# Router sums moved back in VectorE's round, and four overwritten matmuls ahead of the memory read

**Trace summary.** One profiled execution on the slowest core, in us unless ns is written; L12 is line 12 of the kernel. 1 busy time (PEld: TensorE's weight loads), 2 busy tenths in 40 slices (PEclk: granted clock), 3 DMA queues, 4 the chain that ended last, 5 costly groups with the idle time before them and its releaser, 6 DMA issues. The chain is left out here.

```text
span 1662.6 us, 31706 instructions
## 1 busy us (share of the span) xinstructions
PE 1502.7 (90%) x8951; PEld 1324.1 (80%) x8951; DVE 1325.5 (80%) x3470; ACT 1113.1 (67%) x2593; POOL 1047.5 (63%) x1161
## 2 busy tenths in 40 slices
PE   5799999999999999999999998699679999999994
PEld 4678888888888788888888887588579999999993
DVE  7788888888888788888888887377668998899882
ACT  3687887887887787887877878332156666666661
POOL 6568878878878878878878867546513222322321
PEclk9799999999999999999999999855589999999997
DMA  4000000000000000000000000112368878887775
GB/s 172 1 14 20 2 14 20 2 14 20 1 14 21 3 14 20 1 14 20 1 14 2 1 1 1 41 64 75 101 224 223 234 226 220 226 238 216 198 181 133
DMA packets 62033, 124.98 MB, mean 75 GB/s; under 512 B 20942, under 2 KB 21070, under 8 KB 61792
## 3 DMA queue, kind: packets, MB, share of 16 engines
q1 hardware_dynamic: 51408, 102.24, 19.4%
q0 software_dynamic: 10304, 20.59, 6.6%
q10 hardware_dynamic: 144, 0.07, 0.0%
HBM read 106.08 MB, written 24.71 MB: 79 GB/s over the span
## 5 line engine op out<-in xcount | busy, mean ns | idle before, releaser
L546 POOL TENSOR_SCALAR probs<-probs,row_inv 128x512 f32<-128x512 f32 (+3 forms) x512 | 302.0, 607 | 15.0 <-DVE row_inv L441 15.0
L313 ACT ACTIVATE probs<-probs,neg_max 128x512 f32<-128x512 f32 (+3 forms) x512 | 281.7, 552 | 28.3 <-DVE neg_max L434 25.3
L434 DVE CUSTOM_DVE_ANT_0 probs<-bank,causal 128x512 f32<-128x512 f32 (+3 forms) x512 | 220.7, 485 | 54.9 <-PE bank L208 53.9
L1246 POOL DMA_INDIRECT acc<-ctx_raw,idx x46 | 74.5, 1620 | 294.9 <-ACT ctx_raw L1399 280.6
L218 PE MATMUL bank<-ident,probs 128*128 128x128 f32 x1280 | 185.0, 275 | 60.0 <-DVE pt_lo L422 56.0
L422 DVE TENSOR_TENSOR pt_lo<-bank,pt_hi 128x512 fp32r<-128x512 f32 (+1 forms) x384 | 216.4, 591 | 26.3 <-ACT pt_hi L306 26.3
L218 PEld LDWEIGHTS bank<-ident,probs 128*128 128x128 f32 x1280 | 149.6, 141 | 96.5 <-DVE pt_lo L422 59.1
L537 POOL TENSOR_TENSOR rot<-rot,sin 128x512 f32<-128x512 f32 (+1 forms) x96 | 123.5, 1287 | 156.6 <-DVE rot L453 152.1
L1327 PE MATMUL bank<-xt_hi,gu_hi 128*128 128x256 f32 x736 | 208.6, 283 | 2.0 <-DVE xt_lo L422 1.5
L1327 PE MATMUL bank<-xt_hi,gu_lo 128*128 128x256 f32 x736 | 206.8, 281 | 0.0
L1327 PE MATMUL bank<-xt_lo,gu_hi 128*128 128x256 f32 x736 | 206.7, 281 | 0.0
(11 more groups left out here) (203 smaller groups left out, 4115.9 us busy)
## 6 DMA issues: line engine op xcount, KB each, us to landing
gu_raw<-in_gate_up SPq DMA_DIRECT2D x92, 512.0 KB, 4.4
dn_raw<-in_down SPq DMA_DIRECT2D x92, 256.0 KB, 3.7
w_raw<-in_wqkv SPq DMA_DIRECT2D x8, 768.0 KB, 4.4
w_raw<-in_wo_rows SPq DMA_DIRECT2D x8, 512.0 KB, 3.5
h_rows<-ln_h SPq DMA_DIRECT2D x16, 256.0 KB, 2.0
acc<-x_res SPq DMA_DIRECT2D x4, 1024.0 KB, 4.9
x_res<-in_x SPq DMA_DIRECT2D x3, 1024.0 KB, 11.2
ctx_raw<-in_ctx SPq DMA_DIRECT2D x2, 512.0 KB, 6.3
```

The costliest lines, as they stand in the source:

```text
L313: nc.scalar.activation(row, row, ACT.Exp, bias=neg_max[:, hb, i:i + 1], scale=-1.0, accum_out=row_sum[:, hb, i:i + 1]).then_inc(s["exp_don ...
L434: nc.vector.tensor_tensor_reduce(out=probs[:, hb, P_AT[i]:P_AT[i] + (i + 1) * P], in0=S_BANK[k][:, at:at + (i + 1) * P], in1=causal[:, (QB ...
L546: nc.gpsimd.tensor_scalar(row, row, row_inv[:, hb, i:i + 1], 0.0, ALU.mult, ALU.add).then_inc(s["pnorm_done"], 1)
```

**Timings so far.**

- median of 3 runs: 1660.87 us (1659.72 to 1661.71)
- the profiled execution: time / span: 1664.38 / 1662.6 us
- PE busy: 1502.7 us (90%)
- DVE busy: 1325.5 us (80%)
- ACT busy: 1113.1 us (67%)
- POOL busy: 1047.5 us (63%)
- mean granted TensorE clock: 0.941

**Computes.**

```python
# x: (4, 512, 512) after self-attention; memory: (4, 64, 512)
h = layernorm(x)
scores = einsum('bsd,bmd->bsm', h, memory) / sqrt(512)      # masked with -1e30
x = x + softmax(scores) @ memory
h = layernorm(x).reshape(2048, 512)
logits = h @ router_weight.T + router_bias                  # (2048, 8)
top_vals, top_idx = top_k(logits, 2)
top_w = softmax(top_vals)
# gate_up, clipped SwiGLU and down of the 8 experts, weighted by top_w and added to x
```

**Modification.** On DVE, the five steps that work on the router's logits go from the round's start to behind the two low parts. On PE, four matmuls of 128x128 weights by 512 columns are put ahead of each tile's read. They write the bank that the read then overwrites, so the wait for that bank's last reader (`x_mem`) stands ahead of them, and the wait for the low part (`at_lo`) behind them.

```diff
@@ pe_read(pe, t)
             if t % QB == 0:
                 pe.wait_ge(z["ctx_lo_done"], t // QB + 1)
+            wait(pe, z["x_mem"], t)
+            for c in range(DC):
+                nc.tensor.matmul(A_OUT[:, :], ctx_hi[:, t // QB, c * P:(c + 1) * P], ctx_hi[:, t // QB, :], start=True, stop=True)
             pe.wait_ge(z["at_lo"], t + 1)
-            wait(pe, z["x_mem"], t)
             nc.tensor.matmul(A_OUT[:, :], a_st[:, :], ctx_hi[:, t // QB, :], start=True, stop=False)
             nc.tensor.matmul(A_OUT[:, :], a_st[:, :], ctx_lo[:, t // QB, :], start=False, stop=True).then_inc(z["read_done"], 1)
@@ DVE's round
-                    on(lambda t: dve_logits(dve, t), k, TOP_AT)
                     on(lambda t: dve_m_scores(dve, t), k, EXP_AT)
-                    on(lambda t: dve_logits_sum(dve, t), k, TOP_AT)
                     on_q(lambda q: dve_q_hot(dve, q), k, 1)
                     on(lambda t: dve_m_neg(dve, t), k, EXP_AT)
-                    on(lambda t: dve_top(dve, t), k, TOP_AT)
                     on_q(lambda q: dve_q_share(dve, q), k, 2)
                     on(lambda t: dve_x_mem(dve, t), k, ADD_AT)
-                    on(lambda t: dve_top_at(dve, t), k, TOP_AT)
-                    on_q(lambda q: dve_q_diff(dve, q), k, 0)
                     norms = [("m_", k, x_res[:, k, :], stats, mv, var_eps)] if k < TT else []
...
                     on(lambda t: dve_at(dve, t), k, READ_AT)
                     on(lambda t: dve_ht(dve, t), k, H_AT)
+                    on(lambda t: dve_logits(dve, t), k, TOP_AT)
+                    on(lambda t: dve_logits_sum(dve, t), k, TOP_AT)
+                    on(lambda t: dve_top(dve, t), k, TOP_AT)
+                    on(lambda t: dve_top_at(dve, t), k, TOP_AT)
+                    on_q(lambda q: dve_q_diff(dve, q), k, 0)
                     on(lambda t: dve_m_sum(dve, t), k, EXP_AT)
```

**Outcome.** Change in run time: -0.27%.

| | before | changed |
|---|---|---|
| median | 1660.55 us (1658.55 to 1665.12, 12 runs) | 1657.23 us (1652.23 to 1660.96, 12 runs) |
| ratio | | 0.9973, 95% interval 0.9962 to 0.9984 |
| profiled execution: time / span | 1664.38 / 1662.6 us | 1658.67 / 1656.9 us |
| mean granted TensorE clock | 0.941 | 0.962 |

The kernel is 3 to 4.5 us faster: 3.3 us between the medians, whose quotient is 0.9980, and 4.5 us by the ratio in the table.

A forecast was written before the change was run, and what follows sets the result against it. The prediction took the kernel's end to hang on 16 routing rounds, mostly PE's work at the low clock; going from 6.58 to about 6.0 us each saves 16 x 0.58 = 9 us, giving 1652 us, range 1641 to 1671.

The forecast's parts named there:

- DVE's wait at the round's head: Routing rounds: DVE opens each waiting for the logits, 2.48 us in one row; removing it is worth 0.35 us a round.
- rounds of 6.22 us at the low clock: Routing rounds before the change: the shortest take 6.22 us, all PE's own work at 1.2 GHz.
- The four matmuls take 1.7 us a round at the low clock and 0.9 at the high one: PE ahead of each tile's read: four 512-column matmuls add 1.7 us a round at the lower clock, 0.9 at 2.4 GHz.
- A round wholly at the low clock: Routing round with the clock staying low: PE needs 6.22 + 1.7 = 7.9 us.
- They raise the clock for about 40% of the time: Routing rounds: clock rises in most, falls in their thinner half, about 40% at 2.4 GHz; PE's 7.9 us becomes 5.7.
- The matmuls bring the round from 6.22 to about 6.0 us, so 16 rounds gain 9 us in all: Routing rounds: PE's 5.7 us plus stalls gives about 6.0 against 6.58; 16 x 0.58 = 9 us less.
- this bound: Routing rounds: DVE's own work, about 4.75 us a round, below the 5.7 us forecast for PE.
- the 6.58 us a round: Routing rounds before the change: distance between tiles' logits starts, from 1092.79 to 1178.31 us over 13 rounds.
- Stalls at POOL's bursts: Routing rounds: stalls there and at the clock's changes bring the round from 5.7 to about 6.0 us.
- The strongest way to the other side: Routing rounds: clock stays at 0.50, extra columns paid in full, 21 us more, 1682 us; chance of slower 0.22.

**Why the prediction was right in direction and about twice too large.**

The kernel got faster since DVE no longer waits for the router's logits at the start of its round. With that move alone it took 1654.67 us, 0.9963 of the kernel before; with the four matmuls alone 1660.48 us, 0.9999; with both 1657.23 us, 0.9973, and 0.9957 in a later set of runs. With the move alone and one bare wait for the logits put back at the round's head it took 1660.80 us, 0.9999. Each ratio is to the kernel before, timed alongside. From 1085 to 1180 us DVE stood 21.9 us for the logits in the kernel before and 1.6 us with the move alone. So the removed wait is the main cause of the outcome, and the matmuls add nothing that can be measured.

Point by point:

- *DVE's wait at the round's head (2.48 us in one row) costs about 0.35 us a round.* Right in the wait, and the size agrees partly by luck: 16 rounds of 0.35 are 5.6 us, and the move alone gained 6.1 us by the ratio and 7.0 by the medians. The forecast had rounds of 6.22 us at the low clock left, all of them PE's work. In the profile of the move alone 13 rounds take 76.5 us, 5.9 each, as the clock is up in some of them (mean 0.64 over the 90 us from 1090). And the 0.35 was counted from an execution that took 3.8 us more than the median.
- *The four matmuls take 1.7 us a round at the low clock and 0.9 at the high one.* Right: 1.85 us and 1.02 us on the changed kernel's timeline. A round wholly at the low clock was forecast at 7.9 us and one took 7.81.
- *They raise the clock for about 40% of the time.* Right in kind and too low: a mean of 0.83 from 1090 to 1180 is two thirds of the time at 2.4 GHz. Nine matmuls of 16 columns in place of the four, with about the same PE time, left a mean clock of 0.61 with PE busy 89.7 of 90 us, and the kernel took 1673.29 us. The Trainium skill, "TensorE: Matmul & The Clock Gate", section "Part 1: The HAM clock gate", says that "the default state is throttled, and activity releases the throttle". The trace agrees in so far as the clock rose with the four matmuls, but a busy PE alone did not bring it up: in the kernel before, PE is busy 10.00 of the 10 us from 1100 at a granted clock of 0.50.
- *The matmuls bring the round from 6.22 to about 6.0 us, so 16 rounds gain 9 us in all.* This is the step that failed, in the comparison and not in the round: 13 rounds of the changed kernel's profile average 6.1 us. First, some 3.5 of the 9 us were to come from the matmuls, and they gave nothing measurable: 0.9999 with DVE's old order, and no clear change with the new one. About the same PE time in nine narrow matmuls cost 1.0081, so the clock that comes with the wide ones is worth about what they cost and no more. The rounds they were set against, 6.22 us at a clock of 0.50, are not those that the move alone leaves: 5.9 us on average at 0.64, with 4.5 to 5.7 us among the first six. At the high clock the round is DVE's, 4.89 us with DVE busy 9.46 of 10 us, so a faster PE only idles; the forecast named this bound but took an average rate in front of it. When the clock is low, the matmuls are paid in full: in the profiles a round at the low clock behind the lane masks, with PE busy all the time, takes 7.81 us with them and 5.99 without. Second, the 6.58 us a round from which all of the gain was counted come from an execution of 1664.38 us at a mean clock of 0.941, against a median of 1660.55 us. An estimate: if these 3.8 us lie in the 16 rounds, they are 0.24 us of each, and the same sum from the median would have given 5 to 6 us and not 9. That the excess lies there is not shown, as no other execution of that kernel has a trace; the kernel with the four matmuls alone speaks for it, with 13 rounds of 80.7 us against 85.5 in the profiles and no difference in the times.
- *Stalls at POOL's bursts.* Right for the changed kernel: the two rounds around the first lane masks take 7.25 and 9.81 us, and the masks, 7.3 us in a row on POOL, are on the chain that ended last. In the kernel before the same two rounds take 6.97 and 8.00 us, and there the chain runs through DVE's lane work and PE. In the profiles of all four kernels with the wide matmuls these first lane masks are on the chain, and in none of the other four. More wide matmuls that held the mean clock at 0.92 from 1130 to 1140 left them at 7.25 and 9.01 us, with POOL busy 9.58 of 10 us.
- *The strongest way to the other side, a clock that stays at 0.50 and 21 us more.* It did not come for the wide matmuls; the nine narrow ones, at a mean clock of 0.61, took 12 us more than the kernel before.

Not settled: how much of the gain of the move comes through the clock. The move alone has a median mean clock of 0.951 over 8 runs, the kernel before 0.945 over 22, and with the bare wait put back it is 0.946, as in the kernel before. An estimate from these runs: at mean clocks of 0.947 to 0.950 four runs of the move alone average 1655.6 us and six of the kernel before 1659.6, so that about 4 of the 6 to 7 us don't hang on the clock. Why the clock rises more often with the move is open. That a higher mean clock need not make the kernel faster is shown by the four matmuls alone: 0.959 to 0.964, and a ratio of 0.9999.

**What to carry to other kernels.**

Look for an in-order engine that opens its loop by waiting for the newest result of another one, when older work stands behind that wait: moving the wait behind the work that others need adds no work, and here it was the whole gain. Count a forecast from an execution near the median: here the profiled one was 3.8 us above it, against a gain of 3 to 7 us. Before paying work to raise the matmul clock, look which engine bounds the round once the clock is up, and measure against the kernel with the other half of the change already made. A change of two halves needs its two halves timed apart; a mean clock that rose from 0.94 to 0.96 looked like the cause and was not.

**What the runs showed of the hardware.**

- One instruction stream meets different clocks from one execution to the next, and its time goes with them. In 22 executions of the kernel before, those at 0.941 to 0.943 took 1663.46 to 1665.23 us and those at 0.948 or 0.949 took 1658.45 to 1659.44. The changed kernel's 12 runs go from 1652.23 to 1660.96 us, with mean clocks of 0.960 to 0.967, the slowest at 0.960. In one profile two rounds around 1140 run at the low clock for most or all of their length (9.81 and 7.81 us), in another those same rounds take 9.15 and 4.54.
- PE's being busy and its clock do not go together here. The same PE instructions had a mean clock of 0.64 over the 90 us from 1090 in the profile of the move alone, with PE busy 77.8 us, and 0.50 in that of the kernel before, with PE busy 85.9 us. With nine narrow matmuls a tile PE was busy 89.7 us at 0.61.
- At the low clock the two fp32r matmuls of the read, 512 columns each, start 0.43 us apart (1140.95 and 1141.38 in the changed kernel). At the high clock the two of the read start 0.23 us apart (1107.68 and 1107.91). The Trainium skill, "TensorE: Matmul & The Clock Gate", section "Wait — 56ns, not 53.3ns?", gives 426.7 and 215.7 ns for 512 columns: the low one agrees, the high one is a little longer here.
